# Block attention and the second 64-expert routing as one stage; the state kernel computed beside the first experts

### What does this kernel compute?

```python
x = x + 0.5 * L0_ffn(layernorm(x))
x = x + L0_attn(layernorm(x))          # 8 heads of 16, softmax within blocks of 64 tokens
x = x + 0.5 * L0_ffn(layernorm(x))
...
x = x + L1_attn(layernorm(x), ...)     # uses k = 2 Re(sum_n C' exp(dt A l)), the state kernel

def L0_ffn(x):                         # 64 experts, top 8, at most 160 tokens an expert
    shared = (x1 * silu(x2)) @ shared_w2.T     # h = x @ shared_w1.T, split in x1, x2
    gates = softmax(x @ wg.T);  w, e = top_k(gates, 8);  w = w / max(sum(w), eps)
    rank = place of (token, e) among the tokens of e, in token order; valid = rank < 160
    y = expert_e(x) * w where valid, summed over a token's 8 experts
    return shared + y
```

### Which lines change?

Attention and the second routing become one block over steps b from -5 to 25. A group of four tiles enters the routing when its two attention steps are done: its rows at step 3 + 2n, logits at 4 + 2n, choice at 5 + 2n, slots and scatters at 6 + 2n. The choice is by marking the eight largest gates, and slots are read off as the eight largest keys, without the one-hot array of 2048 elements. The shared feed-forward runs for its eight groups at steps 17 to 24, in attention's PSUM banks. The state kernel moves to the first `experts`, whose loops on VectorE and ScalarE are written out in full. The first mixture's routing stays as it is.

```diff
+class Routing:
+    E, K, CAP, F = 64, 8, 160, 3
+    DEPTH = 4
+    NONE = 65536.0
+    SURE = -(-SLOTS // (K * GT))
+    PER = 16 * TPG * K
+    def __init__(self, ph, c, m, front, logits, hidden, out):
+        E = self.E
+        self.nc, self.c, self.m = ph.nc, c, m
+        self.hidden, self.out = hidden, out
+        self.front, self.rank, self.logits = front[:, :], front[:, 0:TPG * E], logits[:, 0:TPG * E]
...
+    def pool_start(self, g):
+        g.sem_inc(self.rows_free, self.DEPTH)
+        self.last_slot = g.to_reg(SLOTS - 1)
+    def pool_scatter(self, g, n, sent):
+        u = n % self.DEPTH
+        for t in range(TPG):
+            for j in range(self.K):
+                g.indirect_dma_start(out=self.m.rows, out_offset=bass.IndirectOffsetOnAxis(
+                    ap=self.idx[u][:, t, j:j + 1], axis=0), in_=self.row[u][:, t, :], in_offset=None,
+                    bounds_check=self.last_slot, oob_is_err=False).then_inc(sent, 16)
+    def pool_send(self, g, n):
+        g.wait_ge(self.rows_ready, TPG * (n + 1))
+        g.wait_ge(self.idx_ready, n + 1)
+        if n == 0:
+            g.wait_ge(self.m.rows_cleared, self.m.ROWS_CLEARED)
+        if n < self.SURE:
+            self.pool_scatter(g, n, self.early[n % 2])
+            if n:
+                g.wait_ge(self.early[1 - n % 2], self.PER * ((n + 1) // 2))
+                g.sem_inc(self.rows_free, 1)
+            return
+        g.wait_ge(self.full_ready, n - self.SURE + 1)
+        least = g.value_load(self.full[n % self.DEPTH][0:1, 0:1], min_val=0, max_val=TOKENS)
+        with g.If(least < self.CAP):
+            self.pool_scatter(g, n, self.sent)
+            g.wait_ge(self.sent, self.PER * (n - self.SURE + 1))
+        if n == self.SURE:
+            g.wait_ge(self.early[1 - self.SURE % 2], self.PER * ((self.SURE + 1) // 2))
+            g.sem_inc(self.rows_free, 1)
+        g.sem_inc(self.rows_free, 1)
...
+    def dve_rows(self, v, n):
+        a, u = TPG * n, n % self.DEPTH
+        v.wait_ge(self.rsqrt.solved, n + 1)
+        v.wait_ge(self.rows_free, n + 1)
+        for t in range(TPG):
+            self.nc.vector.tensor_scalar(self.row[u][:, t, 0:D], self.c.x[:, a + t, :], self.mv[:, a + t, 0:1],
+                                         self.rsqrt.y[:, t:t + 1], ALU.subtract, ALU.mult).then_inc(self.rows_ready, 1)
...
+    def dve_choose(self, v, n):
+        V, u = self.nc.vector, n % 2
+        for t in range(TPG):
+            ins = V.max(self.top[:, t, :], self.gates[:, t, :])
+        self.step(v, ins)
+        for t in range(TPG):
+            ins = V.match_replace(self.left[:, t, :], self.top[:, t, :], self.gates[:, t, :], -1.0)
+        self.step(v, ins)
+        V.tensor_scalar(self.mask[:, :, :], self.left[:, :, :], 0.0, None, ALU.is_lt).then_inc(self.masked, 1)
+        v.wait_ge(self.masked, n + 1)
+        if n == 0:
+            v.wait_ge(self.consts, 2)
+        with self.nc.allow_low_precision("counts up to 32"):
+            for t in range(TPG):
+                nxt = self.before[u][:, t + 1, :] if t + 1 < TPG else self.before[1 - u][:, 0, :]
+                ins = V.tensor_tensor(nxt, self.before[u][:, t, :], self.mask[:, t, :], ALU.add)
+                if t + 1 < TPG:
+                    self.step(v, ins)
+            ins.then_inc(self.before_ready, 1)
+    def dve_slots(self, v, n):
+        V, u, E = self.nc.vector, n % self.DEPTH, self.E
+        v.wait_ge(self.ranked, n + 1)
+        r3 = self.rank.rearrange("p (t e) -> p t e", t=TPG)
+        V.scalar_tensor_tensor(out=self.valid[:, :, :], in0=r3, scalar=float(self.CAP), in1=self.mask[:, :, :],
+                               op0=ALU.is_lt, op1=ALU.mult)
+        if n >= self.SURE:
+            V.tensor_reduce(self.least[:, :], self.rank[:, 0:E], AX_X, ALU.min).then_inc(self.least_ready, 1)
+        V.tensor_tensor(self.key[:, :, :], self.base[:, :].unsqueeze(1).to_broadcast([P, TPG, E]), r3, ALU.subtract
+                        ).then_inc(self.rank_read, 1)
+        v.wait_ge(self.rank_read, n + 1)
+        self.step(v, V.tensor_tensor(self.key[:, :, :], self.key[:, :, :], self.valid[:, :, :], ALU.mult))
+        for t in range(TPG):
+            ins = V.max(self.last[:, t, :], self.key[:, t, :])
+        self.step(v, ins)
+        V.tensor_scalar(self.idx[u][:, :, :], self.last[:, :, :], -1.0, self.NONE, ALU.mult, ALU.add).then_inc(self.idx_ready, 1)
+        if n >= self.SURE:
+            v.wait_ge(self.least_ready, n - self.SURE + 1)
+            V.tensor_copy(self.full[u][:, :], self.least[:, :]).then_inc(self.full_ready, 1)
...
+    def pe_hidden(self, pe, k, f):
+        q = self.F * k + f
+        if q == 0:
+            pe.wait_ge(self.shared_in, 32)
+        pe.wait_ge(self.xT_ready, k + 1)
+        if q >= 2:
+            pe.wait_ge(self.gated, q - 1)
+        for j in range(2):
+            ins = self.nc.tensor.matmul(self.hidden[q % 2][j][:, :], self.w1[:, (self.F * j + f) * P:(self.F * j + f + 1) * P],
+                                        self.xT[k][:, :], start=True, stop=True)
+        ins.then_inc(self.h_done, 1)
+    def pe_shared(self, pe, k):
+        for f in range(self.F):
+            if f == self.F - 1 and k:
+                self.pe_out(pe, k - 1)
+            self.pe_hidden(pe, k, f)
...
+    def steps(self):
+        return range(-5, self.NB + GROUPS + 2)
+    def group(self, b, first):
+        g, odd = divmod(b - first, 2)
+        return g if not odd and 0 <= g < GROUPS else None
+    def shared(self, b):
+        k = b - self.NB - 1
+        return k if 0 <= k < GROUPS else None
...
-        for n in range(self.NB):
-            self.pool_residual(g, n)
+        for b in self.steps():
+            for n in (range(2) if b == -5 else (b + 6,)):
+                if self.real(n):
+                    self.pool_residual(g, n)
+            if self.group(b, 6) is not None:
+                self.r.pool_send(g, self.group(b, 6))
...
+    def dve(self, v):
+        r = self.r
         self.norms.dve(v, 0)
         self.dve_rows(v, 0)
         self.norms.dve(v, 1)
-        for b in range(-5, self.NB + 1):
+        r.dve_start(v)
+        for b in self.steps():
+            to_row, to_gate, to_choose, to_slot = (self.group(b, n) for n in (3, 4, 5, 6))
             if self.real(b + 2):
                 self.dve_maxima(v, b + 2)
-            side(b)
+            if to_row is not None:
+                r.dve_rows(v, to_row)
+            if to_slot is not None:
+                r.dve_slots(v, to_slot)
+            if to_gate is not None:
+                r.dve_centre(v, to_gate)
             if self.real(b - 1):
                 self.dve_divide(v, b - 1)
-            side(b)
             if self.real(b + 4):
                 self.dve_values(v, b + 4)
-            side(b)
             if self.real(b + 6):
                 self.dve_rows(v, b + 6)
-            if self.real(b - 2):
-                finished(b - 2)
+            if to_gate is not None:
+                r.dve_gates(v, to_gate)
+            if to_choose is not None:
+                r.dve_choose(v, to_choose)
+                r.dve_weights(v, to_choose)
             if self.real(b - 1):
                 self.dve_finish(v, b - 1)
+                v.wait_ge(self.finished, b)
+                r.dve_stats(v, b - 1)
+            if self.group(b, 2) is not None:
+                r.dve_root(v, self.group(b, 2))
+            if self.shared(b) is not None:
+                r.dve_shared(v, self.shared(b))
+        r.dve_add(v, GROUPS - 1)
...
+        if self.group(n, 3) is not None:
+            pe.wait_ge(self.r.xT_ready, self.group(n, 3) + 1)
+        if self.group(n, 4) is not None:
+            pe.wait_ge(self.r.l_ready, self.group(n, 4) + 1)
+        if self.group(n, 6) is not None:
+            pe.wait_ge(self.r.rank_read, self.group(n, 6) + 1)
...
+                if self.shared(b) == 0:
+                    pe.wait_ge(self.p_ready, 4 * self.NB)
+                    pe.wait_ge(self.v_ready, self.NB)
+                    pe.wait_ge(self.finished, self.NB)
+                r.pe_shared(pe, self.shared(b))
+        r.pe_out(pe, GROUPS - 1)
...
-        c.kz_of["l1a"] = nc.dram_tensor("l1a_kernel", (D, W_KZ), F32, kind="Internal").ap()
-        sk = StateKernel(ph, w, c.kz_of["l1a"])
+        at.r = Routing(ph, c, m, *at.acc, (at.strip[0:2], at.strip[2:4]), (at.fb, at.pb))
...
+            sk.act_rates(a_)
+            for n in range(units):
+                unrolled(units, V, n, step)
+                if n == 6:
+                    sk.act_lengths(a_)
+                if n == 16:
+                    sk.act_angles(a_)
...
+            steps = sk.steps(v)
+            for n in range(units):
+                unrolled(units, V, n, step)
+                if not 9 <= n < 19:
+                    next(steps, None)
+            for _ in steps:
+                pass
...
         route(nc, c, name + "r", w, c.x, m, "L0_ffn_wg", 64, 8, 160, "softmax", mats, shared=True)
```

(250 more changed lines are left out.)

19 lines of the change are left out of this document (9 added, 10 removed).

### What did one profiled run look like?

How to read it: one execution, slowest core, us unless ns; L and a number is a source line. 1 busy time by engine, 2 the same in 40 slices (tenths; PEclk the granted TensorE clock), 3 DMA queues, 4 the chain that set the end, 5 groups by cost and what they waited for, 6 DMA issues and landing times. The chain is left out here.

```text
span 3757.2 us, 69951 instructions
## 1 busy us (share of the span) xinstructions
PE 2708.3 (72%) x24898; PEld 1764.5 (47%) x24898; DVE 2187.6 (58%) x5859; ACT 1428.8 (38%) x3006; POOL 1881.8 (50%) x2248
## 2 busy tenths in 40 slices
PE   3449947634698447899988999462788986999462
PEld 2238835422588133555555555352233333555352
DVE  6662347566433536478834775413699998676413
ACT  2112214211122314256542566133666661566233
POOL 4767750077277212257752111565688784111564
PEclk7779978677899778789987999586899997899586
DMA  8208951110398473000000000132212120010123
GB/s 335 69 6 212 227 129 36 46 68 18 90 222 204 162 204 121 9 17 16 17 2 15 18 18 12 53 83 72 90 46 90 48 88 12 18 21 12 53 82 90
DMA packets 222761, 294.24 MB, mean 78 GB/s; under 512 B 36342, under 2 KB 179575, under 8 KB 216320
## 3 DMA queue, kind: packets, MB, share of 16 engines
q1 hardware_dynamic: 168576, 245.68, 21.1%
q0 software_dynamic: 47616, 39.44, 5.4%
q10 hardware_dynamic: 6272, 5.24, 0.6%
HBM read 181.91 MB, written 107.12 MB: 77 GB/s over the span
## 5 line engine op out<-in xcount | busy, mean ns | idle before, releaser
L3637 PE MATMUL l3am_y<-l3am_hc,ident 128*128 128x512 f32 x512 | 286.8, 644 | 77.5 <-DVE l3am_hc L3526 77.2
L3297 POOL TENSOR_TENSOR l3am_db<-l3am_du,l3am_bs 128x512 f32<-128x512 f32 x256 | 318.5, 1273 | 47.6 <-DVE l3am_hh L3518 46.8
L3518 DVE TENSOR_TENSOR_SCAN l3am_hh<-l3am_dA,l3am_db 128x512 f32<-128x512 f32 x256 | 299.5, 1206 | 19.5 <-ACT l3am_dA L3427 10.1
L911 POOL TENSOR_TENSOR l2a_pT<-l2a_pT,kept 128x512 int32<-128x512 int32 x192 | 242.0, 1274 | 127.7 <-ACT l2a_pT L1114 127.3
L2628 POOL DMA_INDIRECT l0f_table<-l0f2e_y,l0f2e_idx x128 | 178.9, 1398 | 112.5 <-DVE l0f2e_idx L2600 66.0
L999 DVE CUSTOM_DVE_ANT_0 l2a_junk<-l2a_s,addend 128x256 f32<-128x256 f32 x512 | 187.3, 421 | 76.9 <-PE l2a_s L1228 63.4
L2211 POOL DMA_INDIRECT l0f_rows<-l0f1r_row,l0f1r_idx x160 | 173.9, 1087 | 83.8 <-issue 83.8
L2628 POOL DMA_INDIRECT l0f_table<-l0f1e_y,l0f1e_idx x128 | 178.9, 1398 | 67.2 <-issue 34.4
L992 DVE TENSOR_REDUCE l3f2a_mx<-l3f2a_s 128x2 f32<-128x512 f32 x256 | 165.6, 685 | 67.5 <-PE l3f2a_s L1228 66.2
L992 DVE TENSOR_REDUCE l3f1a_mx<-l3f1a_s 128x2 f32<-128x512 f32 x256 | 165.6, 685 | 67.0 <-PE l3f1a_s L1228 65.7
L3637 PEld LDWEIGHTS l3am_y<-l3am_hc,ident 128*128 128x128 f32 x512 | 96.3, 201 | 206.0 <-DVE l3am_hc L3526 142.3
(11 more groups left out here) (843 smaller groups left out, 7110.3 us busy)
## 6 DMA issues: line engine op xcount, KB each, us to landing
l3am_bs<-l3a_b SPq DMA_DIRECT2D x32, 1024.0 KB, 6.6
l0f1m_w<-in_L_ffn_expert_w SPq DMA_DIRECT2D x64, 384.0 KB
l0f2m_w<-in_L_ffn_expert_w SPq DMA_DIRECT2D x64, 384.0 KB, 3.2
l0f_rows<-blank SPq DMA_DIRECT2D x8, 1930.0 KB, 20.5
l0f1m_w<-in_L_ffn_expert_w SPq DMA_DIRECT2D x64, 192.0 KB
l0f2m_w<-in_L_ffn_expert_w SPq DMA_DIRECT2D x64, 192.0 KB, 3.5
l1a_top<-l1a_kernel SPq DMA_DIRECT2D x12, 1024.0 KB, 12.2
l3f_rows<-blank SPq DMA_DIRECT2D x8, 1440.0 KB, 11.1
```

Of the source, the lines that this page charges most:

```text
L911: self.nc.gpsimd.tensor_tensor(t, t, self.kept[:, f // 8 % 2, :].unsqueeze(1).to_broadcast([P, 2, 2 * P]), ALU.mult).then_inc(self.cut_g, 1)
L3297: G.tensor_tensor(db[j][n % 2][:, :], du[j][k % 2][:, :], bs[s // QUARTER][:, s % QUARTER, :], ALU.mult).then_inc(db_ready[j], 1)
L3518: V.tensor_tensor_scan(hh[j][n % 2][:, :], dA[j][n % 2][:, :], db[j][n % 2][:, :], 0.0, ALU.mult, ALU.add).then_inc(h_ready, 1)
L3637: T.matmul(yb[j][:, :], c.ident[:, :], hc[j][n % 2][:, :], start=(s == 0), stop=(s == N - 1)).then_inc(summed, 1)
```

### How fast was the old version?

| what | value |
|---|---|
| time, median of 3 | 3745.82 us (3744.85 to 3753.74) |
| profiled execution's span | 3757.2 us |
| first experts: first and last output row product starts | 282.5 and 506.1 us |
| GpSimd's first instruction of the attention stage | 542.58 us |
| first and last logits of the second routing centred | 734.9 and 956.6 us |
| first row loads of the second experts | 982.83 us |
| second experts: first and last output row product starts | 995.9 and 1217.6 us |
| busy over the span: PE, DVE, ACT, POOL | 72%, 58%, 38%, 50% |

### What was expected?

Bound: attention then routing, afterwards GpSimd's scatters. First scatter at 640, fourth group landed at 808, two steps 24, shared feed-forward 75: experts near 908, 75 us saved, 10 given back; predicted 3681 us, range 3645 to 3730.

### What happened to the run time?

The kernel now needs 1.7% less time.

The changed kernel takes 3687.22 us (median of 4 runs, 3673.85 to 3688.14) against 3747.07 us (median of 4 too); the ratio is 0.9832, with a 95% interval of 0.9814 to 0.985: about 60 us faster. The profiled executions differ by more, 3757.2 and 3685.5 us, because that of before lay 10 us above its median.

What follows compares the result with a forecast made beforehand.

Steps and rivals of the forecast that it cites:

- Attention and routing one behind the other: Stretch from 542.6 us to the second experts' first row load at 982.8 us: attention, then routing, 440 us.
- GpSimd's chain of four groups: In the second routing: 128 scatters at about 1.3 us pitch, 41 us a group, 165 us in all, not shortened.
- A step of attention: In the merged stage: attention delivers a group every two steps of about 9 us.
- The rows of group 6: Merged stage, step 15, four row buffers: VectorE waits for group 3's scatters to land, ahead of attention's last divide and finish.
- 75 us saved in the merged stage: Second experts start near 908 us instead of 983, after attention, routing and shared feed-forward: 75 us saved.
- The state kernel beside the first experts: Some fifty VectorE pieces of up to 1.2 us go beside the first experts, VectorE busy 30%: 10 us given back.
- The way to a slower kernel: State pieces delay each unit's gating fully, 60 us; shared tail at lower clock, 30 us more: 3760 us; slower 0.07.

### Why was the prediction right, and which term missed?

The main cause of the measured 60 us: routing starts within attention, so GpSimd's 128 scatters begin 120.0 us earlier in the stage (89.7 us after GpSimd has scaled attention's query bias instead of 209.7), and the second experts begin 91.1 us earlier in it; 20.6 us are given back ahead of it. With the same new routing placed behind attention, the stage was 56.6 us longer and the kernel took 3725.18 us instead of 3687.22; the times differ by less, as later stages with the same code were 20.9 us shorter in that execution. So overlap is the larger part of the 91.1 us, and 34.5 us are not overlap: 8.7 us from an attention relieved of the state kernel, and 25.8 us from the new routing itself, 14.1 of these because the scatters run without being held up by passes over 2048 elements; how the other 11.7 us divide between the shorter choice and the stage boundary that is gone, no run shows.

Point by point:

- *Attention and routing one behind the other set the time of this stretch, and GpSimd's chain of four groups can't be shortened, only begun sooner.* Right in the main: after the change the chain took 164.6 us from the first to the last scatter, as forecast, and GpSimd did not idle in between except for 0.3 us of issue a scatter; three short additions of its own lay between. But it had taken 177.0 us before, so it could be shortened after all: the scatters were held up by the very passes over 2048 elements that the change drops. The forecast took the pitch of a single scatter, 1.01 us and 0.30 us of issue; the mean of all 128 in its rows, 139.3 us and 38.7 us of issue, is 1.39 us, which makes 178 us. And passes and scatters did not alternate: the rows have a single wait for VectorE, 26.4 us before the first scatter. So that 165 us came true is luck in part: nothing in the forecast made the scatters faster. A step of attention, put at about 9 us, was 8.8 us on the mean of the stage, though 10.1 us between the two residual additions that the rows show.
- *The rows of group 6 wait for the fourth group's landing, with attention's last divide and finish behind them.* Right, and the wait is seen in place: VectorE stood 38.7 us and went on 1.5 us after the last scatter's record ended. With eight row buffers instead of four, these waits were gone, the stage was 76.6 us shorter and the kernel took 3604.95 us. So the row buffers bounded this stage of the changed kernel.
- *75 us saved in the merged stage.* It was 91.1. Each term was a few us too long; with the 20.6 us taken off by which the whole stage began later, the first scatter fell at 635 instead of 640, the buffer of the fourth group came back at 802 instead of 808, 20 us went from there to the first shared matmul instead of 24, and the shared feed-forward took 69 us up to the row loads instead of 75.
- *The state kernel beside the first experts costs 10 us.* This is the term that missed: 20.6 us. The forecast read a VectorE busy 30% as nearly free. The pieces of up to 1.2 us stand between one unit's output product and the next unit's gating, and TensorE waits for that gating: 33.6 us of such waits with the pieces, 1.1 us without them. With the pieces left out, and the state kernel computed elsewhere, the experts' products took 222.4 us from first to last instead of 241.8.
- *The way to a slower kernel: pieces delaying every gating in full, 60 us, and a shared feed-forward at the lower clock.* A third of the first happened. The second did not: TensorE's granted clock was 0.50, its lower level, over the 20 us from 820 us, before the feed-forward began at 843 us, 0.84 over 840 to 860 us and 1.00 from 860 to 900 us.

The two errors, 16 us too little gained and 10.6 us too much hoped for in the experts, went against each other, so 3681 us lay closer to the 3687.22 us measured than its terms did. With both terms right the sum would have been 3675 us; the 12 us from there lie within the spread of executions (the profiled one of before was 11 us above the median that the sum started from). The nearness of the number is luck in part.

The Trainium skill, in "Perfetto Trace Analysis", section "Optimization Strategy", advises interleaving regimes whose most-contended engines differ, and says that a gap repeating in the engine that should be saturated can mean too few buffers for the next tile. The trace agrees with the first: 56.6 us for the interleaving of attention with the scatters. For the second it shows a neighbouring case: the waits (19.8, 14.8 and 38.7 us) stood on VectorE, while the scatters of the saturated GpSimd had no gaps, and four more buffers still gave 76.6 us.

### What carries over to other kernels?

When a stage with a fixed serial chain on one engine, here 128 scatters at 1.28 us, is merged into another, first bring the chain's start forward, then look for what lies behind its buffers in the same queue: an in-order engine that waits for a row buffer also holds back work that has nothing to do with it, and more buffers freed 76.6 us. Work moved beside a busy stage is priced by its length against the slack between the operations of the chain that it is put into, not by the idle share of its engine: about 60 us of VectorE pieces at 30% load still cost 19 us. And a merged kernel should be split once by experiment into overlap and cheaper work: here 56.6 and 34.5 us.

### What did the runs show of the hardware?

The forecast took a scatter to cost the same whatever VectorE does. It does not. In the kernel before, the timelines of VectorE and of GpSimd over the same stretch show it (start us, duration us, what):

```profile
773.14 2.29 DVE L2300 TENSOR_TENSOR l0f2r_hot<-expert_id,l0f2r_topf 128x2048 f32<-128x2048 f32 x1
775.46 3.59 DVE L2304 TENSOR_REDUCE l0f2r_mask<-l0f2r_hot 128x256 bf16<-128x2048 f32 x1
...
783.30 2.29 DVE L2339 TENSOR_TENSOR l0f2r_pick<-l0f2r_hot,l0f2r_slot 128x2048 f32<-128x2048 f32 x1
```

```profile
771.93 0.98 POOL L2211 DMA_INDIRECT l0f_rows<-l0f2r_row,l0f2r_idx  x1 [0.30 <-issue]
773.22 3.06 POOL L2211 DMA_INDIRECT l0f_rows<-l0f2r_row,l0f2r_idx  x1 [0.30 <-issue]
776.58 0.98 POOL L2211 DMA_INDIRECT l0f_rows<-l0f2r_row,l0f2r_idx  x1 [0.30 <-issue]
777.86 0.98 POOL L2211 DMA_INDIRECT l0f_rows<-l0f2r_row,l0f2r_idx  x1 [0.30 <-issue]
...
784.50 1.94 POOL L2211 DMA_INDIRECT l0f_rows<-l0f2r_row,l0f2r_idx  x1 [0.30 <-issue]
```

A scatter that begins within a two-input pass over 2048 elements ends about 0.85 us after the pass does (775.43 to 776.28, 785.59 to 786.44; the same in all 11 cases), so it takes up to 3.06 us instead of 0.98. Ten scatters that began up to 0.4 us ahead of such a pass kept 0.98 us, and so did those beside the one-input reductions, one of 3.59 us and one of 2.29 us, which is the length of the two-input passes. After the change the longest of the 128 took 1.10 us. The Trainium skill, in "GPSIMD Engine Reference", section "Key points", says that GpSimd shares its SBUF interfaces with VectorE and contends with VectorE instructions that have two SBUF inputs; the trace agrees, and it is an argument for one-input operations beside a chain of scatters. No run here changed the number of inputs alone.

Executions of one kernel spread by up to 36 us (3730.86 to 3766.98 us in 19 runs of the kernel before), and the profiled executions of two kernels differ in stages that no edit touched. The stretch between the window attention's last maximum and the next attention's first, identical code, with the columns of the stretches above, in the changed kernel and then in the one with routing after attention:

```profile
1827.00:1961.00 134.00, 109.70 (x720) 71.10 (x720) 41.64 (x163) 48.80 (x81) 54.52 (x85) 0.81 0.03 7
```

```profile
1885.00:2009.00 124.00, 99.51 (x724) 66.28 (x728) 42.89 (x166) 48.44 (x81) 54.95 (x85) 0.89 0.03 8
```

Ten us, at a granted clock of 0.81 against 0.89; nine more lie between that attention's last maximum and the next experts' first output product (155 against 146 us, at 0.57 against 0.62). From the second experts on, the execution with routing after attention was 20.9 us shorter (2738.7 against 2759.6 us), so its stage is 56.6 us longer in the trace while the time differs by 38 us. In the kernel before, the two stretches took 289.5 us together and in the changed kernel 289.0, so the comparison of these two is not touched by it. What sets the clock of an execution there stays open.

A scatter's record is not its landing: the 128 scatters of the changed kernel last 0.97 us each by the median and take 2.1 us from issue to landing. The Trainium skill, in "Perfetto Trace Analysis", section "DMA Instruction — SWDGE (GPSIMD)", says that the profiler's end of such an instruction is the end of descriptor generation and not of the data's movement; the trace agrees. For the chain it was the issue pitch of 1.28 us that counted, since only the last landing is waited for in the open.
